# Product u of the clamped feed-forward in full float32, from an unsplit copy of the transposed rows

## The diff under test

The transposed rows y are copied from PSUM to a float32 tile `yt` (ScalarE, two halves). Product u multiplies this copy with an unsplit A, eight matmuls in float32, and A is loaded once and not split. The high part `yh` is made from the copy by one ScalarE instruction in tile 4, the low part `yl` by one VectorE instruction in tile 5, in place of the two halves read from PSUM in tile 3. The transposes of tile 4 wait for the copy, and z waits for the low part.

```diff
-        ah, al = sb("a1_hi", [P, KT, ER], FR), sb("a1_lo", [P, KT, ER], FR)
+        a1 = sb("a1", [P, KT, ER])
...
+        yt = sb("y_t", [P, KT, P])
...
-        SPLITS += [(b_t, bh[:, :], bl[:, :]), (a_t, ah[:, :, :].rearrange("p k a -> p (k a)"),
-                                               al[:, :, :].rearrange("p k a -> p (k a)"))]
+        SPLITS += [(b_t, bh[:, :], bl[:, :])]
...
+            sp.dma_start(a1[:, :, :].rearrange("p k a -> p (k a)"), a_t).then_inc(a1_in, 16)
...
-            def y_high(b):
+            def y_out(b):
                 for h in range(2):
                     act.wait_ge(yt_mm, 2 * b + h + 1)
                     if not fixed(b, 1):
-                        act.wait_ge(z_mm, 2 * b)
-                    nc.scalar.activation(yh[:, 4 * h:4 * h + 4, :],
+                        act.wait_ge(yt_lo, b)
+                        act.wait_ge(ut_mm, b)
+                    nc.scalar.activation(yt[:, 4 * h:4 * h + 4, :],
                                          ps_t[h][:, :].rearrange("p (k t) -> p k t", t=P),
-                                         ACT.Copy).then_inc(yt_hi, 1)
+                                         ACT.Copy).then_inc(yt_sb, 1)
+
+            def y_high(b):
+                act.wait_ge(yt_sb, 2 * (b + 1))
+                if not fixed(b, 1):
+                    act.wait_ge(z_mm, 2 * b)
+                nc.scalar.activation(yh[:, :, :], yt[:, :, :], ACT.Copy).then_inc(yt_hi, 1)
...
                     if n == 3 and ffn:
+                        y_out(b - 1)
+                    if n == 4 and ffn:
                         y_high(b - 1)
...
             def y_low(b):
-                for h in range(2):
-                    dve.wait_ge(yt_hi, 2 * b + h + 1)
-                    nc.vector.tensor_tensor(yl[:, 4 * h:4 * h + 4, :],
-                                            ps_t[h][:, :].rearrange("p (k t) -> p k t", t=P),
-                                            yh[:, 4 * h:4 * h + 4, :].bitcast(FP), ALU.subtract).then_inc(yt_lo, 1)
+                dve.wait_ge(yt_hi, b + 1)
+                nc.vector.tensor_tensor(yl[:, :, :], yt[:, :, :], yh[:, :, :].bitcast(FP),
+                                        ALU.subtract).then_inc(yt_lo, 1)
...
-                    if n == 3 and ffn:
-                        y_low(b - 1)
...
                     if n == 5 and ffn:
+                        y_low(b - 1)
                         u_low(b - 1)
...
                     if behind_y:
-                        pe.wait_ge(yt_lo, 2 * (b - 1) + h + 1)
+                        pe.wait_ge(yt_sb, 2 * (b - 1) + h + 1)
...
             def u_product(b):
-                pe.wait_ge(yt_lo, 2 * (b + 1))
-                pe.wait_ge(stage_lo, len(SPLITS))
-                if not fixed(b, 1):
+                pe.wait_ge(yt_sb, 2 * (b + 1))
+                if fixed(b, 1):
+                    pe.wait_ge(a1_in, 16)
+                else:
                     pe.wait_ge(sq_z, 2 * b)
                 for k in range(KT):
-                    ins = exact3(nc, ps_f[:, 0:P], (ah[:, k, :], al[:, k, :]), (yh[:, k, :], yl[:, k, :]),
-                                 k == 0, k == KT - 1)
+                    ins = nc.tensor.matmul(ps_f[:, 0:P], a1[:, k, :], yt[:, k, :], start=k == 0, stop=k == KT - 1)
                 ins.then_inc(ut_mm, 1)
...
                     if h == 0:
+                        pe.wait_ge(yt_lo, b + 1)
                         pe.wait_ge(sq_m, 2 * b + 2)
```

More of the change, by code:

```diff
@@ L1039, in attention_and_clamped_ffn @@
         t_hi, t_lo, x3_r = sem("t_hi"), sem("t_lo"), sem("x3_r")
-        y_r, yt_hi, yt_lo = sem("y2_r"), sem("yt2_hi"), sem("yt2_lo")
+        y_r, yt_sb, yt_hi, yt_lo = sem("y2_r"), sem("yt2_sb"), sem("yt2_hi"), sem("yt2_lo")
+        a1_in = sem("a1_in")
         ut_hi, ut_lo, v_used = sem("ut_hi"), sem("ut_lo"), sem("v_used")
@@ L1319, in _ @@
             z_squares(B - 2, 1)
+            y_out(B - 1)
             y_high(B - 1)
@@ L1570, in m_product @@
                 if h == 0:
+                    if fixed(b, 1):
+                        pe.wait_ge(stage_lo, len(SPLITS))
                     pe.wait_ge(ut_lo, b + 1)
```

## The computation

```python
# first layer: autocorrelation attention and a routed low-rank feed-forward, each added to x
x = x + tanh(g_xattn[0]) * autocorrelation(layernorm(x), ctx, ctx)
x = x + tanh(g_ffn[0]) * routed_ffn(layernorm(x), ...)
# second layer, per batch (ctx is k and v, 1024 x 1024 scores over 128 rows)
scores = einsum('bcn,bcm->bnm', ctx, layernorm(x)) / sqrt(128)
x = x + tanh(g_xattn[1]) * einsum('bnm,bcm->bcn', softmax(scores), ctx)
y = layernorm(x)
z = einsum('bsd,od->bso', y, W) + b                # 1024 x 1024 weights
u = einsum('bsd,edr->ebsr', y, A)                  # 8 experts of rank 16: 128 columns
m = einsum('ebsr,ero,e->bso', u, Bm, p_scores)
gamma = minimum(0.5 * norm(z) / (norm(m) + 1e-6), 1.0)
x = x + tanh(g_ffn[1]) * (z + gamma * m)
```

## The kernel as it stood

| | |
|---|---|
| time, median of 3 runs | 1509.08 us (1506.87 to 1509.81) |
| span of the profiled execution | 1503.7 us |
| busy in it: TensorE, VectorE, ScalarE, GpSimd | 1355.2, 1050.2, 621.3, 448.0 us |
| second phase, 752 to 1463 us: TensorE, VectorE, ScalarE, GpSimd busy | 688.82, 478.57, 374.98, 275.56 of 711 us |
| mean granted TensorE clock there, as a share of full speed | 1.00 |
| last stretch, 1463 to 1504 us: TensorE busy, clock | 23.57 of 41 us, 0.68 |
| TensorE's waits in 900 to 1463 us: for q_lo (GpSimd), for residual x (VectorE), for y_t_lo (VectorE) | 11.4 us in 11, 1.9 us in 2, 1.2 us in 7 |

### Profiler output for the unedited kernel

The page is one execution under the profiler, slowest core; times in us unless marked ns, Lnnn a source line. Parts: engine busy times, 40 slices in busy tenths (PEclk is TensorE's granted clock), DMA queues, the critical chain, the costliest instruction groups (busy, mean ns, idle before and its releaser), DMA issues.

```text
span 1503.7 us, 23043 instructions
## 1 busy us (share of the span) xinstructions
PE 1355.2 (90%) x7472; PEld 1108.7 (74%) x7472; DVE 1050.2 (70%) x2417; ACT 621.3 (41%) x1257; POOL 448.0 (30%) x406
## 2 busy tenths in 40 slices
PE   2799999999999999956799999999999999999986
PEld 2577767767777777645688888888888888888874
DVE  6788877787778877726867766776667766776642
ACT  4433322322333333205555554554455554565521
POOL 1222222222212222003434433443344433444310
PEclk8899999999999999977899999999999999999996
DMA  6222212222221221013301110111101101111000
GB/s 243 69 69 67 69 64 70 70 70 70 70 65 60 70 70 56 29 44 126 112 16 57 43 42 30 54 56 42 42 28 56 55 28 44 40 56 43 15 15 28
DMA packets 40995, 88.36 MB, mean 59 GB/s; under 512 B 4224, under 2 KB 21760, under 8 KB 40960
## 3 DMA queue, kind: packets, MB, share of 16 engines
q1 hardware_dynamic: 40960, 87.92, 18.2%
HBM read 54.35 MB, written 16.78 MB: 47 GB/s over the span
## 4 chain that ended last, share of the span: by engine, by line
PE 32%; DVE 8%; issue 7%; POOL 5%; ACT 3%; DMA 0%; DVEq 0%; POOLq 0%; ACTq 0%
PE ps_f L85 5%; PE ps_f L87 5%; PE ps_t L1532 5%; PE ps_f L86 5%; DVE neg_row_max L1367 3%; PE ps_o L85 2%; PE ps_o L87 2%; PE ps_o L86 2%; POOL q_lo L1146 2%; PE ps_s L85 2%; PE ps_s L86 2%; PE ps_s L87 2%; POOL probs L1161 1%; DVE bn L1333 1%; DVE probs_t_lo L1381 1%
## 5 line engine op out<-in xcount | busy, mean ns | idle before, releaser
L1161 POOL TENSOR_SCALAR probs<-probs,row_inv,tanh_gates 128x1024 f32<-128x1024 f32 x128 | 154.1, 1204 | 255.1 <-DVE row_inv L1374 255.1
L1367 DVE TENSOR_REDUCE neg_row_max<-ps_s 128x1 f32<-128x1024 f32 x128 | 155.2, 1213 | 75.0 <-PE ps_s L87 74.8
L1381 DVE TENSOR_TENSOR probs_t_lo<-ps_t,probs_t_hi 128x512 fp32r<-128x512 f32 x256 | 163.8, 681 | 18.3 <-ACT probs_t_hi L1245 18.1
L1236 ACT ACTIVATE probs<-ps_s,neg_row_max 128x1024 f32<-128x1024 f32 x128 | 143.4, 1121 | 65.2 <-DVE neg_row_max L1367 65.2
L1245 ACT ACTIVATE probs_t_hi<-ps_t 128x512 fp32r<-128x512 f32 x256 | 138.5, 594 | 47.6 <-PE ps_t L1532 47.6
L85 PE MATMUL ps_o<-probs_t_hi,v_t_lo 128*128 128x256 f32 x512 | 152.2, 297 | 4.7 <-DVE x L1389 4.7
L1532 PE MATMUL ps_t<-ident,probs 128*128 128x128 f32 x1024 | 140.8, 279 | 15.0 <-DVE probs_t_lo L1381 6.5
L1532 PEld LDWEIGHTS ps_t<-ident,probs 128*128 128x128 f32 x1024 | 117.7, 142 | 48.0 <-POOL probs L1161 16.2
L86 PE MATMUL ps_o<-probs_t_lo,v_t_hi 128*128 128x256 f32 x512 | 145.3, 284 | 0.0
L87 PE MATMUL ps_o<-probs_t_hi,v_t_hi 128*128 128x256 f32 x512 | 145.3, 284 | 0.0
L85 PE MATMUL ps_s<-q_hi,c_lo 128*128 128x512 f32 x256 | 106.7, 417 | 30.8 <-DVE q_lo L1486 16.0
(11 more groups left out here) (213 smaller groups left out, 3410.0 us busy)
## 6 DMA issues: line engine op xcount, KB each, us to landing
ctx<-in_ctx SPq DMA_DIRECT2D x16, 512.0 KB, 3.3
x<-in_x SPq DMA_DIRECT2D x16, 512.0 KB, 3.3
k_cyc_swapped<-k_cyc SPq DMA_DIRECT2D x32, 256.0 KB, 3.4
k_neg_swapped<-k_neg SPq DMA_DIRECT2D x32, 256.0 KB, 3.4
x_dram<-x SPq DMA_DIRECT2D x16, 512.0 KB, 2.6
x2in<-x_dram SPq DMA_DIRECT2D x16, 512.0 KB, 3.3
ctx_stage<-in_ctx SPq DMA_DIRECT2D x16, 512.0 KB, 4.2
ctx_stage<-in_ctx_t SPq DMA_DIRECT2D x16, 512.0 KB, 3.7
```

The costliest lines, as they stand in the source:

```text
L1161: nc.gpsimd.tensor_scalar(pr[n % 2][:, :], pr[n % 2][:, :], rinv[:, n:n + 1], tg[:, 0:1], ALU.mult, ALU.mult).then_inc(prob_r, 1)
L1236: nc.scalar.activation(pr[n % 2][:, :], ps_s[n % 2][:, :], ACT.Exp, bias=nmx[:, n:n + 1], accum_out=rsum[:, n:n + 1]).then_inc(exp_r, 1)
L1367: nc.vector.tensor_reduce(nmx[:, n:n + 1], ps_s[n % 2][:, :], AX.X, ALU.max, negate=True).then_inc(max_r, 1)
L1381: nc.vector.tensor_tensor(ptl[g % 2][part], ps_t[h][:, :].rearrange("p (k t) -> p k t", t=P), pth[g % 2][part].bitcast(FP), ALU.subtract). ...
```

## Measured

The edit hardly moved the run time (+0.3%).

The changed kernel took 1512.2 us (median of 8 runs, 1510.1 to 1514.67) against 1507.18 us before (median of 8, 1503.81 to 1510.82): a ratio of 1.003, 95% interval 1.0018 to 1.0042, so about 5 us slower. The profiled executions span 1510.7 and 1503.7 us. TensorE was busy for 12.5 us less (1342.7 against 1355.2 us) and the kernel took longer all the same.

The account below looks back on a forecast made before the run. TensorE was taken to bound the kernel where the change acts. New stalls of 10 us, less about 2 us in the last batch and one split of A, gave +7 us; 1515 us was predicted, range 1501 to 1523.

Parts of the forecast that it names:

- sum of +7 us: Whole kernel: 14 new TensorE stalls, 10 us, less about 2 us in the last batch and one split of A.
- main term: Second phase, values needing residual group 1: new TensorE stall of about 0.7 us in each of 14 batches, 10 us.
- Residual group 1, 0.7 us a batch: VectorE, tile 5: a 1.27 us subtraction ahead of the residual, slack about 0.5 us, stalls TensorE about 0.7 us a batch.
- The saving on TensorE: Product u 0.9 us and transposes of tile 4 0.1 us a batch, expected back as a longer wait for q_lo.
- The way to the other side: q_lo earlier, statistics begun 1.3 us sooner, residual's slack holds: 14 x 1.0 us saved, about 1494 us; faster 0.22.
- The terms at the edges: Last batch, without the wait for q_lo, gives back about 2 us; one split of A falls out.

## Afterwards

### Why the prediction was right

The prediction was 1515 us, from a sum of +7 us on 1509.08 (which gives 1516); 1512.2 us was measured, 5 us above the 1507.18 of the kernel before: right in direction, and within the range of 1501 to 1523. Its main term named one of two paths that the moved subtraction holds up; that the other, which it did not see, asked for no more time was luck.

**The cause of the loss.** VectorE's subtraction that makes the low part of y (128 x 1024 elements, 1.66 us) moved from tile 3 to tile 5, into a stretch where VectorE has work without a gap and TensorE waits for what comes behind. That makes a steady batch 48.73 us instead of 48.05. It is shown from both sides. With that instruction alone put behind the subtraction of tile 6 and the rest of the change kept, the batch took 48.02 us and the kernel 1501.13 us (ratio to the kernel before 0.9966, 0.9952 to 0.9979). With an instruction of the same size added in that place to the kernel before and nothing else changed, the batch took 48.75 us and the kernel 1518.36 us. ScalarE's additional copy (1.07 us) is in the first of these two kernels and not in the second, so it is not the cause.

**Residual group 1, 0.7 us a batch.** The prediction put the loss down to TensorE's values waiting for the residual that VectorE computes behind the subtraction, with 0.5 us of slack. The values did start 0.67 us late. The size rests on two errors that nearly cancel: the subtraction was counted as 1.27 us and took 1.66, starting beside a GpSimd instruction, but it pushed the residual back by 1.15 us only (16.00 against 14.85 us behind the transposes of y). The clamped sum between them now took 1.28 us, where before it stood beside a GpSimd normalisation and took 1.72:

```profile
1102.31 1.20 POOL L1161 TENSOR_SCALAR probs<-probs,row_inv,tanh_gates 128x1024 f32<-128x1024 f32 x1
...
1102.86 1.72 DVE L1429 SCALAR_TENSOR_TENSOR z<-m,gamma,z 128x1024 f32<-128x1024 f32 x1
```

And that wait is one of two paths. VectorE's clamped sum of the batch before also stands behind the subtraction, ScalarE may write the next m only after that sum has read the old one, and z waits for the square of m. With the residual put ahead of the subtraction the values started on time, z started 0.72 us late all the same, the batch stayed at 48.75 us and the kernel took 1511.22 us. The prediction did not follow this second path; its number held by luck, because the two paths start z within 0.01 us of each other.

**The saving on TensorE.** The prediction saved 0.9 us in product u and 0.1 us ahead of it, and gave both back to the wait of the next batch's scores for q_lo, the low part of that batch's normalised rows, which GpSimd makes. Product u fell from 2.63 to 1.70 us, 0.93 as forecast. The transposes of tile 4, which no longer wait for the subtraction, and the values behind them let u start 0.45 us earlier, not 0.1. All 1.38 us were gone when the next batch's scores started, at 12.81 us behind the transposes of y against 12.82. The wait for q_lo took up 0.54 of it (1.05 to 1.59 us), and a new wait of 0.57 us for GpSimd's normalised tile 5, which the prediction had not seen, most of the rest; 0.27 us are not assigned. That TensorE's work is without price there is shown: with product u issued twice, 1.8 us more a batch, the scores started at 12.84 us and the batch took 48.75 us (the kernel 1515.66 us).

**The way to the other side.** The prediction's strongest rival was that q_lo would come earlier, because VectorE starts the next batch's statistics 1.3 us sooner, and the time fall to about 1494 us. VectorE did start them 1.2 us sooner (1.98 against 3.17 us behind the transposes of y), but ln_out began at 7.51 us against 7.50, since GpSimd computes the row statistic only behind the low part of ctx (2.39 us). With the statistic put ahead of that, and the residual ahead of the subtraction, the scores did start 1.29 us earlier, and the batch shortened by 0.12 us only (48.63 against 48.75 us with the residual alone put ahead; the kernel took 1509.96 us): the path through the clamped sum then set z.

**The terms at the edges.** The prediction took off about 2 us for the last batch and, by its sum, 1 us for the split of A that falls out. The last batch, where no such wait follows u, reached m 2.27 us earlier (7.34 against 9.61 us behind its transposes of y). Then 1.0 us went back, 0.9 of it in the first half of z, which took 9.65 us instead of 8.72: z began sooner behind the transposes (13.54 against 15.72 us), and more of it ran at the lower clock. The granted clock by stretches (start and end, length, busy time and instructions of PE, PEld, DVE, ACT and POOL, granted clock, DMA share, GB/s), first before, then changed:

```profile
1480.00:1485.00 5.00, 3.86 (x11) 3.08 (x12) 0.00 (x0) 1.05 (x3) 0.00 (x0) 0.58 0.00 0
1485.00:1490.00 5.00, 3.46 (x16) 2.54 (x15) 0.86 (x2) 0.72 (x2) 0.00 (x0) 1.00 0.00 0
```

```profile
1485.00:1490.00 5.00, 3.50 (x9) 2.23 (x9) 0.00 (x0) 1.28 (x3) 0.00 (x0) 0.50 0.00 0
1490.00:1495.00 5.00, 5.00 (x19) 4.00 (x17) 0.00 (x0) 0.00 (x0) 0.00 (x0) 0.76 0.00 0
```

Before, z started at 1481.14 us and the clock (1.2 GHz at 0.50, 2.4 GHz at 1.00) was at full speed from 1485 us on; in the changed kernel z started at 1487.25 us and ran at the lower level past 1490 us. From the subtraction for B, which both kernels have (742.12 and 742.95 us), to the first transposes of y the way fell from 11.28 to 10.21 us, 1.1 us for the split of A; but all ahead of it took 0.8 us longer in the changed kernel's profiled execution, which stays open. So the sum of 10 - 2 - 1 = 7 us was 8.7 - 1.4 - 1.1 + 0.8 = 7.0 us in the profiled executions, and 5 us in the medians.

### What to carry to other kernels

An instruction that is moved to another place on an engine that is not the bottleneck is priced by what stands behind it in that engine's order: follow every result behind it to whoever waits for it, buffer releases too, because freeing one of two equal paths gains nothing. Work saved on the busiest engine counts only if no wait for another engine's chain stands between the saving and the end of the period; doubling the saved work is a quick test of that. A gap on one engine is not free if filling it slows the very engine that it waits for.

### What the runs showed of the hardware

In these traces a VectorE instruction with two operands in SBUF and a GpSimd instruction did not run side by side; one waited, and the wait shows as a longer duration. The subtraction for y took 1.22 us with GpSimd idle and 1.66 us when it started 0.58 us before GpSimd's q_lo ended; the normalisation that GpSimd started meanwhile took 2.17 us instead of 1.20, and ended 1.08 us behind the subtraction. The Trainium skill says this in "SBUF — State Buffer", section "SBUF: two separate sides": the two engines share a pair of ports as an exclusive lock, which a VectorE instruction with two SBUF inputs or a GpSimd instruction that reads SBUF takes for its whole length while the other blocks. The trace agrees, and it shows that a small instruction pays as well: with the subtraction moved into tile 4, the row statistic's first step, of 128 elements, took 1.04 us instead of 0.19.

An unsplit float32 matmul of 128 columns shows as two records and took 0.21 to 0.22 us here, so eight of them (1.70 us) beat 24 matmuls on split operands at 0.11 us each (2.63 us).
